# Mixing weights split into three bf16 parts, turned once, and spread by single bf16 matmuls with a constant matrix

**Profile.** How to read it: one execution, slowest core, us unless ns; L and a number is a source line. 1 busy time by engine, 2 the same in 40 slices (tenths; PEclk the granted TensorE clock), 3 DMA queues, 4 the chain that set the end, 5 groups by cost and what they waited for, 6 DMA issues and landing times. The chain is left out here.

```text
span 2427.5 us, 51964 instructions
## 1 busy us (share of the span) xinstructions
PE 1821.4 (75%) x20272; PEld 1023.1 (42%) x20272; DVE 1588.8 (65%) x2206; ACT 889.5 (37%) x1318; POOL 1153.8 (48%) x748
## 2 busy tenths in 40 slices
PE   3488899888998888867777764675899772989920
PEld 1133333333333333333444443564565360678820
DVE  4888888888888887057777782475455428334435
ACT  2255555555555554354444420011323430212211
POOL 6999999999999998000000000010233101710055
PEclk9699999999999999989888975698888855999965
DMA  7555555655566653004433353465111020169933
GB/s 245 146 145 145 143 144 143 144 142 144 145 145 144 146 143 94 16 11 125 95 89 89 89 141 64 143 218 158 18 18 17 1 111 26 52 204 291 289 100 98
DMA packets 307964, 292.60 MB, mean 121 GB/s; under 512 B 148127, under 2 KB 215904, under 8 KB 307680
## 3 DMA queue, kind: packets, MB, share of 16 engines
q1 hardware_dynamic: 285138, 264.79, 41.1%
q10 hardware_dynamic: 17038, 13.08, 1.7%
q0 software_dynamic: 5632, 12.59, 1.6%
HBM read 226.44 MB, written 55.57 MB: 116 GB/s over the span
## 5 line engine op out<-in xcount | busy, mean ns | idle before, releaser
L468 POOL TENSOR_TENSOR read<-state,brow 128x512 f32<-128x512 f32 x256 | 476.1, 1860 | 1.8 <-DVE state L497 1.8
L448 POOL TENSOR_TENSOR inject<-brow,dtx 128x512 f32<-128x512 f32 x256 | 453.8, 1773 | 9.0 <-DMA brow<-row_scratch 9.0
L508 DVE TENSOR_TENSOR pair<-read 128x512 f32<-128x512 f32 x128 | 220.6, 1723 | 141.0 <-POOL read L468 141.0
L497 DVE TENSOR_TENSOR_SCAN state<-decay,inject 128x512 f32<-128x512 f32 x128 | 260.8, 2044 | 10.4 <-POOL inject L448 10.2
L497 DVE TENSOR_TENSOR_SCAN state<-decay,carry,inject 128x512 f32<-128x512 f32 x128 | 260.8, 2052 | 0.2 <-issue 0.2
L213 PE MATMUL p_hid<-act,h 128*128 128x512 f32 x512 | 243.6, 622 | 0.0
L1186 POOL MEMSET sflip<- 128x256 f32 x1 | 0.3, 311 | 491.6 <-POOLq L687 491.6
L223 PE MATMUL p_hid<-gate,h 128*128 128x512 f32 x512 | 231.4, 596 | 0.0
L175 PE MATMUL p_y<-pair,centre 128*128 128x512 f32 x256 | 143.3, 652 | 84.0 <-DVE pair L508 83.8
L2057 POOL DMA_INDIRECT G<-result_scratch,POS x64 | 67.4, 1053 | 209.5 <-PEq L2040 190.3
L329 ACT ACTIVATE decay<-dt,negA 128x512 f32<-128x512 f32 x256 | 162.9, 708 | 9.7 <-DVE dt L482 9.5
(11 more groups left out here) (260 smaller groups left out, 3407.6 us busy)
## 6 DMA issues: line engine op xcount, KB each, us to landing
brow<-row_scratch SPq DMA_DIRECT2D x256, 512.0 KB, 4.8
wts<-in_experts SPq DMA_DIRECT2D x96, 384.0 KB, 4.2
scan_in<-record_scratch SPq DMA_DIRECT2D x32, 768.0 KB, 4.3
record_scratch<-rec SPq DMA_DIRECT2D x8, 2560.0 KB, 12.1
slot_scratch<-zeros SPq DMA_DIRECT2D x12, 512.0 KB, 5.9
xin<-slot_scratch SPq DMA_DIRECT2D x96, 64.0 KB, 4.1
result_scratch<-ys ACTq DMA_DIRECT2D x96, 64.0 KB, 3.9
upper_scratch<-upper SPq DMA_DIRECT2D x32, 128.0 KB, 3.3
```

The source lines that it names most:

```text
L448: nc.gpsimd.tensor_tensor(inject[:, k % INJECTS, :], brow[:, k % ROWS, 0, :], dtx[:, k // N % 2, :], ALU.mult).then_inc(s_inj, 1)
L468: nc.gpsimd.tensor_tensor(read[:, k % READS, :], state[:, k % STATES, :], brow[:, k % ROWS, 1, :], ALU.mult).then_inc(s_read, 1)
L497: nc.vector.tensor_tensor_scan(state[:, k % STATES, :], decay[:, n, :], inject[:, k % INJECTS, :], first, ALU.mult, ALU.add).then_inc(s_st ...
L508: nc.vector.tensor_tensor(pair[:, g % PAIRS, :], read[:, 2 * g % READS, :], read[:, (2 * g + 1) % READS, :], ALU.add).then_inc(s_pair, 1)
```

**Starting point.**

| what | us |
|---|---|
| time, median of 3 runs (2423.73 to 2429.8) | 2426.7 |
| time of the profiled execution | 2429.5 |
| its span | 2427.5 |
| PE busy in the span | 1821.4 |
| DVE busy in the span | 1588.8 |
| from 1700 to 1905 us, PE busy | 179.74 |
| from 1700 to 1905 us, DVE busy | 104.46 |
| spread matmuls (L1366), mean of one of 512 instructions | 0.302 |

**Reference program.**

```python
short = fir(v, fir_short_w)                  # [b, l, 4 heads, 32]
long_ = fir(v, fir_long_w)
gate_in = jnp.concatenate([hs, short.mean(2), long_.mean(2), delta.mean(2)], -1)
logits = jax.nn.gelu(gate_in @ fg_w1.T + fg_b1, approximate=False) @ fg_w2.T + fg_b2
temp = jax.nn.softplus(logit_temp) + 0.0001
wgt = jax.nn.softmax(logits / temp, -1)[:, :, None, :]     # 4 weights for each token
floor = MIN_LOCAL * wgt[..., 3:4]
wloc = jnp.maximum(wgt[..., :2], floor)
wgt = jnp.concatenate([wloc, wgt[..., 2:]], -1)
wgt = wgt / wgt.sum(-1, keepdims=True)
o = wgt[..., 0:1] * short + wgt[..., 1:2] * long_ + wgt[..., 2:3] * delta + wgt[..., 3:4] * v
o = o * jax.lax.rsqrt(jnp.mean(o * o, -1, keepdims=True) + 1e-05) * o_norm_w
return o.reshape(b, l, H * DV) @ o_proj_w.T
```

**Patch.** Instead of one wait on the weights and 16 fp32 matmuls for each half, the weights (32 columns of a sequence) are split by VectorE into three bf16 parts whose sum is the fp32 value, in four more chained operations; one bf16 matmul (`turn`) puts the 96 columns on 96 partitions with the 128 tokens of a block along the row; ScalarE copies that to `turned`; and the spread is one bf16 matmul with a constant 96x128 matrix of zeros and ones, which adds the three parts, for each block of 128 tokens. The constant is loaded at the start of the stage (96 x 32 x 128 in bf16, 786 KB). The diff is whole.

```diff
--- before.py
+++ after.py
@@ -1300,6 +1300,7 @@
 
 
 
+    PARTS, NS_ = 3, S // 128 * BRANCHES
     with ExitStack() as ctx:
         sb, ps, sem = alloc(nc, ctx)
         w1 = sb("fg1", [128, BRANCHES, GH])
@@ -1307,7 +1308,9 @@
         b1, b2 = sb("fg1b", [128, 1]), sb("fg2b", [128, BRANCHES])
         temp = sb("temp", [128, 4])
         headmean, wo, onorm = sb("headmean", [D, D]), sb("wo", [D, D]), sb("onorm", [D, 1])
-        ident, staps = sb("ident_g", [D, D]), sb("staps", [D, SHORT])
+        ident, staps = sb("ident_g", [D, D], BF16), sb("staps", [D, SHORT])
+        spreads = sb("spreads", [PARTS * NS_, NS_, D], BF16)
+        split, turned = sb("split", [128, PARTS, NS_], BF16), sb("turned", [PARTS * NS_, 128], BF16)
         eps = sb("eps_g", [D, 1])
         otile, short = sb("otile", [D, 2, S]), sb("short", [D, 2, S])
         hid = sb("hid_g", [128, S])
@@ -1321,11 +1324,11 @@
         p_h = ps("p_h", [D, 2, T])
         p_w = ps("p_w", [D, BRANCHES, T])
         s_w, s_set, s_o = sem("g_weights"), sem("g_set"), [sem("g_o0"), sem("g_o1")]
-        s_short, s_h, s_hid, s_lg, s_soft, s_exp, s_pw, s_part, s_mix, s_sq, s_mean, s_log, s_rst, s_norm, s_proj, s_out = (
-            sem("g_" + n) for n in ("short", "h", "hid", "lg", "soft", "exp", "pw", "part", "mix", "sq", "mean",
+        s_turn, s_turned, s_short, s_h, s_hid, s_lg, s_soft, s_exp, s_pw, s_part, s_mix, s_sq, s_mean, s_log, s_rst, s_norm, s_proj, s_out = (
+            sem("g_" + n) for n in ("turn", "turned", "short", "h", "hid", "lg", "soft", "exp", "pw", "part", "mix", "sq", "mean",
                                     "log", "rst", "norm", "proj", "out"))
         block = ctx.enter_context(nc.Block())
-        SOFT = 12
+        SOFT = 16
         W = 2 * BRANCHES
         half = [slice(h * T, (h + 1) * T) for h in range(HALVES)]
 
@@ -1337,7 +1340,7 @@
             loads = ((w1[:, :, :], w["fg1"].rearrange("p (k n) -> p k n", k=BRANCHES)), (w2[:, :], w["fg2"][:, :]),
                      (b1[:, :], w["fg_b1"][:, :]), (b2[:, :], w["fg_b2"][:, :]), (temp[:, 0:1], w["logit_temp"][:, :]),
                      (headmean[:, :], w["headmean"][:, :]), (wo[:, :], w["o_proj"][:, :]), (onorm[:, :], w["o_norm"][:, :]),
-                     (ident[:, :], w["ident"][:, :]), (staps[:, :], w["fir_short"][:, :]))
+                     (ident[:, :].bitcast(U16), w["ident_b"][:, :]), (spreads[:, :, :].bitcast(U16), w["spreads"][:, :, :]), (staps[:, :], w["fir_short"][:, :]))
             for dst, src in loads:
                 sp.dma_start(dst, src).then_inc(s_w, 16)
 
@@ -1352,27 +1355,32 @@
 
         @block.tensor
         def _(pe):
-            pe.wait_ge(s_w, 160)
+            pe.wait_ge(s_w, 176)
             pe.wait_ge(s_set, 4)
 
             def spread(b, h):
 
-                pe.wait_ge(s_soft, SOFT * (b + 1))
+                pe.wait_ge(s_turned, b + 1)
                 if started(b) or h:
                     pe.wait_ge(s_part, W * b + BRANCHES * h)
                 for g in range(BRANCHES):
                     for s in range(T // 128):
                         c = (h * (T // 128) + s) * BRANCHES + g
-                        mm = nc.tensor.matmul(p_w[:, g, s * 128:(s + 1) * 128],
-                                              lg[:, 3, c:c + 1].broadcast_to([128, 128]), ident[:, :],
+                        mm = nc.tensor.matmul(p_w[:, g, s * 128:(s + 1) * 128], spreads[:, c, :], turned[:, :],
                                               start=True, stop=True)
                     mm.then_inc(s_pw, 1)
+
+            def turn(b):
+
+                pe.wait_ge(s_soft, SOFT * (b + 1))
+                nc.tensor.matmul(p_h[0:PARTS * NS_, 0, 128:256], split[:, :, :].rearrange("p k c -> p (k c)"), ident[:, :],
+                                 start=True, stop=True).then_inc(s_turn, 1)
 
             def hidden(b, e, i, h):
                 if h == 0:
                     pe.wait_ge(s_o[e], 16 * (i + 1))
                     if started(b):
-                        pe.wait_ge(s_soft, SOFT * (b - 1) + 1)
+                        pe.wait_ge(s_turned, b)
                 elif started(b):
                     pe.wait_ge(s_hid, 2 * b)
                 srcs = (seq_cols(X, b, h * T, T), short[:, e, half[h]], L[:, bass.ds(b * S + h * T, T)], otile[:, e, half[h]])
@@ -1414,6 +1422,8 @@
                 if late:
                     mean(b - 1, 1)
                     project(b - 1, 0)
+                turn(b)
+                if late:
                     project(b - 1, 1)
 
             def late(b):
@@ -1426,7 +1436,7 @@
         @block.scalar
         def _(act):
             nc.scalar.preload_act_table_set(LN_EXP)
-            act.wait_ge(s_w, 160)
+            act.wait_ge(s_w, 176)
             act.wait_ge(s_set, 4)
             nc.scalar.activation(temp[:, 1:2], temp[:, 0:1], ACT.Abs).then_inc(s_set, 1)
             act.wait_ge(s_set, 5)
@@ -1467,6 +1477,10 @@
                 nc.scalar.activation(lg[:, 1, :], lg[:, 0, :], ACT.Exp, scale=temp[:, 3:4]).then_inc(s_exp, 1)
                 if late:
                     factor(b - 1, 1)
+                act.wait_ge(s_turn, b + 1)
+                if late:
+                    act.wait_ge(s_pw, W * b)
+                nc.scalar.copy(turned[:, :], p_h[0:PARTS * NS_, 0, 128:256]).then_inc(s_turned, 1)
 
             def late(b):
                 for h in range(HALVES):
@@ -1499,7 +1513,7 @@
         @block.vector
         def _(dve):
             nc.vector.memset(eps[:, :], EPS).then_inc(s_set, 1)
-            dve.wait_ge(s_w, 160)
+            dve.wait_ge(s_w, 176)
             for k in range(1, BRANCHES):
                 nc.vector.tensor_scalar(w1[:, k, :], w1[:, k, :], 1.0 / H, None, ALU.mult).then_inc(s_set, 1)
 
@@ -1539,9 +1553,13 @@
                     chain(b, nc.vector.tensor_tensor(view(2)[:, :, g], view(2)[:, :, g], flo[:, :], ALU.max))
                 chain(b, nc.vector.tensor_reduce(small[:, 1, :], view(2), AX.X, ALU.add))
                 chain(b, nc.vector.reciprocal(small[:, 3, :], small[:, 1, :]))
+                chain(b, nc.vector.tensor_tensor(view(3), view(2), over(small[:, 3, :]), ALU.mult))
                 if started(b):
-                    dve.wait_ge(s_pw, W * b)
-                chain(b, nc.vector.tensor_tensor(view(3), view(2), over(small[:, 3, :]), ALU.mult))
+                    dve.wait_ge(s_turn, b)
+                chain(b, nc.vector.tensor_copy(split[:, 0, :], lg[:, 3, :]))
+                chain(b, nc.vector.tensor_tensor(lg[:, 2, :], lg[:, 3, :], split[:, 0, :], ALU.subtract))
+                chain(b, nc.vector.tensor_copy(split[:, 1, :], lg[:, 2, :]))
+                chain(b, nc.vector.tensor_tensor(split[:, 2, :], lg[:, 2, :], split[:, 1, :], ALU.subtract))
 
             def short_fir(b, e):
                 if from_third(b):
@@ -2214,6 +2232,9 @@
     a["headmean"] = np.kron(np.eye(H, dtype=np.float32), np.full((DH, DH), 1.0 / DH, np.float32))
     a["eye32"] = np.ascontiguousarray(np.broadcast_to(np.eye(32, dtype=np.float32).reshape(1, -1), (128, 1024)))
 
+    a["ident_b"] = bf16_ones(np.eye(128, dtype=bool))
+    i32x3 = np.arange(96) % 32
+    a["spreads"] = np.ascontiguousarray(np.broadcast_to(bf16_ones(i32x3[:, None] == i32[None, :])[:, :, None], (96, 32, 128)))
     a["centre"] = np.eye(128, dtype=np.float32) - np.float32(1.0 / D)
     a["ident"] = np.eye(128, dtype=np.float32)
     a["mean_w"] = np.full((128, 128), 1.0 / D, np.float32)
```

**After the run.** The edit saved 0.59% of the run time.

The changed kernel took 2414.28 us (median of 6 runs, 2409.42 to 2418.17), the kernel before, run beside it, 2429.42 us (median of 6). The ratio is 0.9941, with a 95% interval from 0.9926 to 0.9957: 15 us faster.

The account below looks back on a forecast made before the run. It took each of 8 passes as one chain with TensorE nearly always busy. Seven passes gain 14.5 us, the tail 3, less 0.9 in the first pass and 3 for the constant: 13.6 us faster, 2413 us, range 2403 to 2424.

Parts of the forecast that it names:

- The second spread waits for VectorE, so the first one's saving is only partly gained: Half 1's spread starts only at half 0's last product: from 1818.44 to about 1817.3, ending at 1819.2 instead of 1822.17.
- The logits come 3.0 us sooner, and ScalarE's table load and gelus bind there: Behind the second spread: logits at 1823.4 instead of 1826.39; ScalarE's 1.28 us load and two 0.7 us gelus agree.
- The bound of 1.9 us for a bf16 spread: Each spread on TensorE: 16 bf16 instructions at 0.117 us take at most 1.9 us, instead of 4.88 and 3.73.
- Four more chained steps cost 0.9 us; turning and copying are hidden: VectorE ahead of the second norm: four steps of about 0.22 us; turn and copy hide behind norm and projection.
- Each of seven passes gains 2.1 us, the first step loses 0.9: 13.6 us: Per pass, 3.0 us gained less 0.9; seven passes give 14.5, first pass loses 0.9; 13.6 in all with tail and constant.
- The tail gives about 3 us: End of the stage, without hidden layers: the change gains about 3 us more there.
- The constant costs at most 3.7 us, say 3: Start of the stage: loading 786 KB delays it, bounded from 2560 KB taking 12.1 us.
- The rival, TensorE at half clock through both hidden layers (2461 us): Thinner work keeps 1.2 GHz through both hidden layers: a pass loses 7 us, gains 2.1; chance of slower 0.06.

**Why the prediction was right, and which terms were off.**

The main cause: TensorE's spreads of the mixing weights stood on the path of every pass, and as single bf16 matmuls they take 1.91 and 1.07 us instead of 4.88 and 3.73 in the pass that was read. The five passes from sequence 2 to 7 took 22.67 us on average instead of 24.64, and the stage 206.1 us instead of 218.7. The second spread is the larger part of the gain: with it alone put back to fp32, the kernel took 2433.5 us beside 2428.5 for the kernel before, so nothing was left of the gain; its stage grew by 15.3 us over the changed kernel's. With the first spread alone put back it took 2427.0 us, level with the kernel before too, and the stage grew by 11.8. The two add up to 27 us, more than the 12.5 that the stage gained. On the other side stand the costs of the change: without the four small VectorE steps in each of 8 sequences the stage was 10.7 us shorter (7.9 by medians), part of it by the clock, and with the constant loaded behind the first tiles it was 5.1 us shorter (4.4 by medians). 27 less 16 is 11, near 12.5; that these effects simply add up isn't shown.

Point by point, for the forecast of 2413 us, which is 13.6 us faster (2414.3 measured, 15 us faster than the kernel before beside it; 12.5 us in the stage):

- **The second spread waits for VectorE, so the first one's saving is only partly gained.** Right. It starts 0.06 us behind the last product of half 0, with a wait on VectorE recorded. With the first spread 3.87 us longer, a steady pass grew by 1.2 us only.
- **The logits come 3.0 us sooner, and ScalarE's table load and gelus bind there.** Right: from the end of the projection to the logits 12.85 us went by instead of 15.90, with ScalarE busy without a gap ahead of them. What holds the start of its table load is GpSimd's sum of half 0, behind which ScalarE's square runs (1810.18 to 1810.81); the prediction took that start from the trace before without naming what set it. The bound of 1.9 us for a bf16 spread was met by the first (1.91), while the second took 1.07 at full clock; ScalarE hid that difference, so a still shorter second spread would give nothing in such a pass.
- **Four more chained steps cost 0.9 us; turning and copying are hidden.** Right: from the first softmax step to the second projection 5.69 us went by instead of 4.90, and the copy ended at 1798.28, 2 us before the spread that needed it.
- **Each of seven passes gains 2.1 us, the first step loses 0.9: 13.6 us.** (Seven times 2.1 is 14.7, not the 14.5 that was added up; that makes 13.8.) The seven intervals gained 13.9 together, but it was not spread like that, so two steps of it missed: the first interval and the second. The first interval gained 3.99 us: TensorE waits there for the softmax alone, and the first fp32 spread took 6.66 us, nearly all of it at half clock (0.54 on average). The second gained 0.06 us. The five others gained 1.98 each. That the first two make 4.05 together, where 4.2 were forecast, is luck. So is the choice of the pass: the one that was read took 24.8 us, near the mean of 24.64, but others took 22.7 and 25.7.
- **Why one pass gained nothing.** That pass, before, ran at full clock throughout, and the others did not. These are windows of three passes of the kernel before (stretch, its length, busy time of TensorE, its weight loads, VectorE, ScalarE and GpSimd, granted clock, DMA share, GB/s):

```profile
1731.03:1753.69 22.66, 20.01 (x104) 13.22 (x104) 13.34 (x27) 7.82 (x12) 7.57 (x6) 1.00 0.20 24
1753.69:1777.88 24.19, 22.51 (x105) 14.43 (x105) 13.34 (x28) 7.84 (x12) 7.56 (x6) 0.86 0.19 23
1777.88:1803.55 25.67, 22.90 (x104) 15.61 (x104) 13.43 (x27) 7.82 (x12) 7.55 (x6) 0.87 0.17 20
```

  and of two passes after:

```profile
1724.92:1747.52 22.60, 19.18 (x73) 9.68 (x73) 13.80 (x32) 7.98 (x13) 7.48 (x6) 0.77 0.21 24
1770.10:1792.85 22.75, 18.50 (x73) 8.96 (x73) 13.89 (x32) 8.20 (x13) 7.48 (x6) 0.85 0.20 23
```

  The pass of the kernel before at full clock:

```profile
1735.82 1.10 PE L1401 MATMUL p_a<-mix,wo 128*128 128x512 f32 x2 [1.55 <-DVE mix L1572]
...
1742.89 0.68 DVE L1568 TENSOR_TENSOR part<-p_w,V 128x512 f32<-128x512 f32 x1
...
1743.76 3.73 PE L1366 MATMUL p_w<-ident_g,lg 128*128 128x128 f32 x32
...
1751.71 1.95 PE L1388 MATMUL p_h<-fg,hid_g 128*128 128x4 f32 x16
```

  A pass before took 22.7 us at a mean clock of 1.00 and 24.2 to 25.7 at 0.86 to 0.87; a pass after takes 22.5 to 22.9 at 0.76 to 0.85. At full clock the second spread saves 2.66 us (3.73 - 1.07), of which 2.0 reach the logits: from the last product of half 0 to them 6.1 us go by in a pass after (1807.33 to 1813.44), against 8.1 in this one (1743.57 to 1751.71). The split (0.9) and a projection that took 1.10 us in that pass and takes 2.05 after take this back. So in steady passes the change gives back what the half clock took from the fp32 spreads. This balance is worked out from the rows; no run held the clock at full.
- **The tail gives about 3 us.** Right: 3.08.
- **The constant costs at most 3.7 us, say 3.** Nearly right for the load itself, and short for the whole start. The bound was scaled down from the bytes of a larger store. (786 thousand bytes are 768 of the profile's KB, which makes it 3.6.) The first softmax step came 4.5 us later behind the first load (26.83 us instead of 22.35). TensorE's first matmul, which waits for a tile that is loaded behind the constant, moved by 3.5 of these: from 10.66 to 14.14 us behind the first load. The last 1.0 us came in the first hidden layers, which do the same work in both kernels but ran at a lower granted clock (0.74 instead of 0.81); the prediction had no term for it. The first matmul in the kernel before, and the windows from there to the logits in the kernels before and after:

```profile
1696.37 2.05 PE L1382 MATMUL p_h<-X,fg 128*128 128x512 f32 x2 [17.81 <-DMA otile<-O]
1696.37:1706.07 9.70, 8.92 (x16) 3.64 (x17) 0.68 (x1) 2.69 (x4) 0.00 (x0) 0.81 0.38 33
1693.25:1703.93 10.68, 9.90 (x16) 4.01 (x16) 1.90 (x2) 2.69 (x4) 0.00 (x0) 0.74 0.29 26
```

  With the constant moved behind the first tiles the 4.5 us came back in full (22.34 us against 22.35 before), the first matmul at 10.71 us. In the three other kernels that load it first, the first softmax step came 2.9 to 3.7 us later than before, and the first matmul 3.3 to 3.8.
- **The rival, TensorE at half clock through both hidden layers (2461 us).** It did not come. The clock was 0.56 in the stretch from 1802.5 to 1805, in the first hidden layer, and 1.00 from there to 1811; the slow part fell where TensorE would have waited for VectorE's products, of which wait 0.35 us was left.

**What to carry to other kernels.**

Before pricing a faster piece on the busiest engine, ask what else its successor waits for: with one spread put back at a time, the first cost 3.9 us of TensorE's time and a steady pass 1.2 of them, the second typically 2.8 and a pass 1.9. Read several passes of a loop with their granted clock, not one: here they differed by 3 us with the same work, and the change paid in the slow ones and not in the one at full clock. A constant for such a trick is to be loaded behind what the stage needs first; here 768 KB ahead of the last weights and the first tile moved TensorE's first matmul by 3.3 to 3.8 us, a quarter of the 13.9 us that the passes gained.

**What the runs showed of the hardware.**

- Sixteen bf16 matmuls of 128 columns follow each other at 0.107 us at half clock (spread at 1800.37, next matmul at 1802.08) and at 0.057 us at full clock (1807.39 to 1808.30). The Trainium skill, page TensorE: Matmul & The Clock Gate, section "Wait — 56ns, not 53.3ns?", has 106.7 and 55.6 ns for that; the trace agrees.
- An fp32 matmul of 128 columns (with 128 rows of weights, where the bf16 one has 96) took 0.224 us at full clock in the kernel before (16 from 1818.44 to 1822.02), 3.9 times the bf16 one. The Trainium skill, page FP8 and Floating Point Precision, section "TensorE Precision Notes", says that true FP32 makes four passes through the array; the time in the trace fits that.
- Where the clock rises and falls differs between kernels and passes at the same place of the program: before the change the first fp32 spread took 3.73 us in one pass, 4.88 in another and 6.66 in the first; with the first spread alone put back it took 5.78; and with the second alone put back the clock fell inside that one (5.46 us against 3.84 in the other steady passes), behind two idle stretches of 0.89 and 1.27 us. A duration of TensorE read from one pass is therefore not one to price all passes with.
